# Keys 256 to 511 as differences too, two accumulation starts per eight steps, the maxima spread by ScalarE, and another order in the feed-forward part

## The diff under test

Keys 256 to 511 are also kept as differences (minus keys 512 to 767), so that six of a chunk's eight steps add onto what the score buffer holds, and only the first two open an accumulation and multiply `max_rows` in. GpSimd makes these differences in one more subtraction of 128x256 per pair; the rounded copy of the keys has 1280 columns in place of 1024, since the row maxima also need the keys 256 to 511 themselves. `max_rows` has 512 columns in place of 1024, and four ScalarE instructions fill it in place of one VectorE instruction. In the feed-forward part the gated product has three buffers in place of two, the product with the last weights runs two groups behind the gate in place of one, the first gate is computed before the last pair ends, the output of the last pair and its normalisation are moved one group earlier, and some PSUM banks are given out differently. Below is the core of the diff.

```diff
+KEY_AT = (6, 7, 0, 1, 2, 3, 4, 5)
+KEY_COLS = TOKENS + 2 * PART
...
-    key_rows = kq[:, :].rearrange("p a n -> p (a n)")[:, CH:CH + TOKENS]
+    key_rows = kq[:, :].rearrange("p a n -> p (a n)")[:, QUARTER:QUARTER + KEY_COLS]
...
-    heads = sb("heads", [PART, SETS, 2, 2, TOKENS], F32R)
-    max_rows = sb("max_rows", [PART, TOKENS], F32R)
+    keys_hi = sb("keys_hi", [PART, SETS, KEY_COLS], F32R)
+    keys_lo = sb("keys_lo", [PART, SETS, TOKENS], F32R)
+    queries_hi = sb("queries_hi", [PART, SETS, TOKENS], F32R)
+    queries_lo = sb("queries_lo", [PART, SETS, TOKENS], F32R)
+    highs, lows = [keys_hi, queries_hi], [keys_lo, queries_lo]
+    max_rows = sb("max_rows", [PART, CH], F32R)
...
-    tanh_all, h_all = ([probs_flat[:, (2 * i + q) * GT * FFN:(2 * i + q + 1) * GT * FFN] for q in range(2)]
-                    for i in range(2))
+    tanh_all = probs_flat[:, 0:GT * FFN]
+    h_all = [probs_flat[:, (1 + r) * GT * FFN:(2 + r) * GT * FFN] for r in range(3)]
...
     halves = [st[0][:, c] for c in range(2)]
-    gate_up, hT_banks = [mx, st[1]], [ms, po]
+    gate_up, hT_banks, down_banks = [mx, st[1]], [ms, halves[1]], [po, mx[:, 0], mx[:, 1]]
+    h_amax, h_recip = (halves[0][:, i * PART:i * PART + GT * FFN // BLOCK] for i in range(2))
...
-        return bass.ts((tile + HALF) % JT, PART)
+        return bass.ts(KEY_AT[tile], PART)
...
-                nc.gpsimd.tensor_tensor(key_rows[:, 0:CH], raw[0][:, CH:TOKENS], raw[0][:, 0:CH], ALU.subtract)\
-                  .then_inc(rotated, 1)
+                nc.gpsimd.tensor_tensor(key_rows[:, QUARTER:QUARTER + CH], raw[0][:, CH:TOKENS], raw[0][:, 0:CH],
+                                        ALU.subtract)
+                nc.gpsimd.tensor_tensor(key_rows[:, 0:QUARTER], raw[0][:, QUARTER:CH], raw[0][:, CH:CH + QUARTER],
+                                        ALU.subtract).then_inc(rotated, 1)
...
+        def spread_maxima(N, c):
+            filled(act, ("B", N, c))
+            if N > 0 or c > 0:
+                act.wait_ge(st_ps, STEPS * (N - 1) + (JT if c == 0 else STEPS) + 2)
+            act.wait_ge(mask_done, 1)
+            for t in range(HALF):
+                last = nc.scalar.activation(max_rows[:, bass.ts(t, PART)], ms[:, 0:PART], ACT.Copy, scale=mask[:, t:t + 1])
+            last.then_inc(ms_free, 1)
...
+                if (P, d) == (LAST_P, 0):
+                    act.wait_ge(pv_ps, STEPS * PAIRS - JT + FIRST_KEYS)
+                    act.wait_ge(key_part, 4 * PAIRS)
+                    gate_tanh(0, (0,))
...
         def group(g, q):
-            gate_tanh(g, q, (2, 3))
+            gate_tanh(g, (2, 3))
+            if g == 2:
+                normalise_y(GROUPS - 2)
+                normalise_y(GROUPS - 1)
             if g < GROUPS - 1:
...
+                gate_tanh(g + 1, (0, 1))
+            if g > 1:
+                copy_hT(g - 2)
+
+        over_pairs(pair)
+        act.wait_ge(key_sum, keys_added(PAIRS, 0))
+        act.wait_ge(pv_ps, STEPS * PAIRS)
+        gate_tanh(0, (1,))
+        over_groups(group, {4: lambda: y_evac(GROUPS - 2), 5: lambda: y_evac(GROUPS - 1)})
+        copy_hT(GROUPS - 2)
...
-                for kind, X, u in units_at(P, d):
-                    if kind == "B":
-                        spread_maxima(X, u)
...
-        def last_statistics():
-            for u in range(2):
-                accumulate(PAIRS - 1, u)
-            read_out(dve, ("O", PAIRS - 1, 1))
-            tile_statistics(BATCH - 1)
-
         quantise_weights()
         over_pairs(pair)
-        dve.wait_ge(exp_done, STEPS * PAIRS)
-        dve.wait_ge(key_sum, keys_added(PAIRS, 0))
-        dve.wait_ge(pv_ps, STEPS * PAIRS)
+        dve.wait_ge(pv_ps, STEPS * PAIRS - JT + FIRST_KEYS)
+        dve.wait_ge(key_part, 4 * PAIRS)
...
-            wait(dve, hT_ps, GT * (g - 1))
+            wait(dve, hT_ps, GT * (g - 2))
...
-                if t == 2 and g > 1:
-                    add_residual(g - 2, q)
...
+                if t == 2 and g > 2:
+                    add_residual(g - 3)
+                if g == 0 and t == 1:
+                    dve.wait_ge(key_sum, keys_added(PAIRS, 0))
+                    dve.wait_ge(pv_ps, STEPS * PAIRS)
...
+            if g < 2:
+                accumulate(PAIRS - 1, g)
+                read_out(dve, ("O", PAIRS - 1, g))
+                half_statistics(BATCH - 1, g)
             if g == 0:
...
-            if g == 1:
-                last_statistics()
-            if g == 2:
-                seed_shift(ln_rstd, batch_rows(BATCH - 1), BATCH + 2)
-                seed(ln_rstd, batch_rows(BATCH - 1))
-            if g in (3, 4):
-                for last in range(GROUPS - 2, GROUPS):
-                    (maxima_y, reciprocals_y)[g - 3](last)
-            if g in (4, 5):
-                exponents_y(GROUPS + g - 6)
-                constants_y(GROUPS + g - 6)
+            if g in (2, 3):
+                for last in (GROUPS - 2, GROUPS - 1):
+                    (maxima_y, reciprocals_y)[g - 2](last)
+            if g == 4:
+                last_exponents(GROUPS - 1)
...
-            block_scales(h_all[q], h_scale[:, q], GT * FFN // BLOCK)
-            link(scaled(h_all[q], h_all[q], GT * FFN // BLOCK))
-            link(exponents(h_all[q], h_exp[q]))
+            block_scales(h_all[g % 3], h_scale[:, q], GT * FFN // BLOCK, h_amax, h_recip)
+            link(scaled(h_all[g % 3], h_all[g % 3], GT * FFN // BLOCK, h_recip))
+            link(exponents(h_all[g % 3], h_exp[q]))
...
-                round_and_scale(h_all[q], h_exp[q], h_scale[:, q], GT * FFN // BLOCK).then_inc(h_own_done, 1)
-
-        def add_residual(g, q):
+                add_residual(g - 2)
+                round_and_scale(h_all[g % 3], h_exp[q], h_scale[:, q], GT * FFN // BLOCK).then_inc(h_own_done, 1)
+            if g == 1:
+                seed_shift(ln_rstd, batch_rows(BATCH - 1), BATCH + 2)
+                seed(ln_rstd, batch_rows(BATCH - 1))
+            if g == 3:
+                last_exponents(GROUPS - 2)
+
...
+            (k_hi, q_hi), (k_lo, q_lo) = ([t[:, P % SETS] for t in part] for part in (highs, lows))
             tile = KEY_ORDER[jt]
...
-            if tile < HALF:
-                terms += [(one_rows[:, :], max_rows[:, queries])]
+            if tile < 2:
+                terms += [(one_rows[:, :], max_rows[:, :])]
             for n, (stationary, moving) in enumerate(terms):
                 for a in range(2):
                     rows = slice(HD * a, HD * a + HD)
-                    last = mm(st[step_n % 2][:, a], stationary[rows], moving[rows], start=(n == 0 and tile < HALF),
-                              stop=(n == len(terms) - 1), skip_group_check=(tile >= HALF))
+                    last = mm(st[step_n % 2][:, a], stationary[rows], moving[rows], start=(n == 0 and tile < 2),
+                              stop=(n == len(terms) - 1), skip_group_check=(tile >= 2))
...
-                          heads[rows, N % SETS, 0, 0, bass.ts(1 - half, CH)], start=(half == 0), stop=True,
+                last = mm(banks[:, a, :], queries_hi[rows, N % SETS, bass.ts(t, PART)],
+                          keys_hi[rows, N % SETS, keys], start=(half == 0), stop=True,
...
+                if (P, d) == (LAST_P, 0):
+                    pe.wait_ge(mx_free, 16 * PAIRS)
+                    gate_and_up(0, (0,))
...
                 wait(pe, hq_done, g + 1)
-
-            transpose_h(g, q, 0)
-            transpose_h(g, q, 1)
+            if g < GROUPS - 2:
+                wait(pe, y_done, g)
+            else:
+                pe.wait_ge(h_done, GT * GROUPS - 1)
+            transpose_h(g, 0)
...
             for t in range(GT):
+                if t + 1 < GT:
+                    transpose_h(g, t + 1)
                 wait(pe, hT_done, GT * g + t + 1)
                 for c, (k0, kn) in enumerate(KSL):
                     at = (3 * t + c) * PART
-                    last = mm(halves[q][:, t * D:(t + 1) * D], hT[0:kn, at:at + PART], wdT[0:kn, c, :],
+                    last = mm(down_banks[max(0, g - GROUPS + 3)][:, t * D:(t + 1) * D], hT[0:kn, at:at + PART], wdT[0:kn, c, :],
                               start=(c == 0), stop=(c == 2))
-                if t + 2 < GT:
-                    transpose_h(g, q, t + 2)
             last.then_inc(down_ps, 1)
...
+        def group(g, q):
+
+            gate_and_up(g, (2, 3))
+            if g < 2:
+                output_projection(PAIRS - 1, g)
+            if g == 1:
+                read_out(pe, ("O", PAIRS - 1, 1))
+            if g < GROUPS - 1:
+                gate_and_up(g + 1, (0, 1))
+            if g > 1:
+                down(g - 2)
+
+        over_pairs(pair, {-2: ffn_weights})
+        pe.wait_ge(exp_done, STEPS * PAIRS)
+        pe.wait_ge(po_copied, 2 * PAIRS)
+        gate_and_up(0, (1,))
+        over_groups(group, {4: lambda: last_y(GROUPS - 2), 5: lambda: last_y(GROUPS - 1)})
+        down(GROUPS - 2)
+        down(GROUPS - 1)
```

(128 more changed lines are left out.)

## The computation

```python
# attention, on layernorm(x)
qr, kr = rotate(q), rotate(k)                      # 4 x 16 heads x 1024 x 64
probs = softmax(einsum('bhid,bhjd->bhij', qr, kr) * 64 ** -0.5)
x = x + einsum('bhij,bhjd->bhid', probs, v) @ w_out + b_out
# feed-forward part, on layernorm(x); fp4_linear rounds both operands in blocks of 16
gate, y = fp4_linear(x, w_gate), fp4_linear(x, w_up)      # 128 -> 352
x = x + fp4_linear(silu(gate) * y, w_down)                # 352 -> 128
```

## Baseline

| view | value |
|---|---|
| time, median of 3 runs | 1664.45 us |
| the profiled execution, its own time and its span | 1665.25 us, 1663.4 us |
| TensorE busy, share of the span | 1569.4 us, 94% |
| VectorE busy | 1178.7 us, 71% |
| ScalarE busy | 721.7 us, 43% |
| GpSimd busy | 1332.8 us, 80% |
| busy in the stretch from 1300 to 1400 us: TensorE, VectorE, ScalarE, GpSimd | 99.64, 73.01, 47.91, 86.20 us |
| busy in the stretch from 1600 to 1620 us: the same | 12.59, 17.24, 5.13, 12.52 us |
| the chain that ended last: TensorE, VectorE, GpSimd | 82%, 14%, 2% of the span |

### Profiler output for the unedited kernel

The page is one execution under the profiler, slowest core; times in us unless marked ns, Lnnn a source line. Parts: engine busy times, 40 slices in busy tenths (PEclk is TensorE's granted clock), DMA queues, the critical chain, the costliest instruction groups (busy, mean ns, idle before and its releaser), DMA issues.

```text
span 1663.4 us, 25122 instructions
## 1 busy us (share of the span) xinstructions
PE 1569.4 (94%) x9513; PEld 816.1 (49%) x9513; DVE 1178.7 (71%) x1440; ACT 721.7 (43%) x941; POOL 1332.8 (80%) x761
## 2 busy tenths in 40 slices
PE   3899999999999999999999999999999999997666
PEld 1345555554554554555545545555554554554445
DVE  4777776667777777767677777766777777654776
ACT  1244444544444544544444545444444544542222
POOL 4578888778888888988778888898778889865673
PEclk9799999999999999999999999999999999999797
DMA  4111111111111111111111111111111111100000
GB/s 127 43 30 42 46 46 38 46 46 44 42 27 46 46 33 46 46 38 46 46 46 41 30 43 46 33 46 46 38 45 46 45 41 33 28 16 15 13 13 26
DMA packets 69191, 67.06 MB, mean 40 GB/s; under 512 B 26512, under 2 KB 52432, under 8 KB 69072
## 3 DMA queue, kind: packets, MB, share of 16 engines
q1 hardware_dynamic: 69072, 65.46, 15.7%
HBM read 29.25 MB, written 2.62 MB: 19 GB/s over the span
## 4 chain that ended last, share of the span: by engine, by line
PE 82%; DVE 14%; POOL 2%; issue 2%; ACT 0%; DMA 0%; DVEq 0%; POOLq 0%
PE po L1085 28%; PE st L1072 20%; PE mx L1123 10%; PE ms L1108 8%; DVE negmax L821 5%; PE ms L1096 4%; PE ms L1149 4%; PE ms L1140 4%; DVE max_rows L835 3%; PE ms L1131 1%; DVE probs L778 1%; PE mx L1208 1%; DVE amax L772 1%; PE st L1208 1%; POOL psum_keys L367 1%
## 5 line engine op out<-in xcount | busy, mean ns | idle before, releaser
L821 DVE TENSOR_REDUCE negmax<-mx 128x2 f32<-128x1024 f32 x504 | 615.7, 1222 | 358.9 <-PE mx L1123 358.9
L621 ACT ACTIVATE probs<-st 128x1024 f32<-128x1024 f32 x512 | 497.0, 1022 | 487.1 <-PE st L1072 487.1
L367 POOL TENSOR_TENSOR psum_keys<-psum_keys,probs 128x1024 f32<-128x1024 f32 x256 | 608.0, 2375 | 110.6 <-ACT probs L621 90.3
L1085 PE MATMUL po<-probs,v 128*64 128x512 f32 x2048 | 495.7, 605 | 0.0
L1072 PE MATMUL st<-heads 64*128 64x512 f32 x3072 | 419.3, 391 | 0.0
L1072 PEld LDWEIGHTS st<-heads 64*128 64x128 f32 x3072 | 289.7, 185 | 59.3 <-issue 2.4
L1085 PEld LDWEIGHTS po<-probs,v 128*64 128x64 f32 x2048 | 124.3, 136 | 255.8 <-issue 146.9
L1123 PE MATMUL mx<-heads 64*128 64x512 f32 x1008 | 239.5, 471 | 9.6 <-DVE negmax L821 3.6
L367 POOL TENSOR_TENSOR psum_keys<-probs 128x1024 f32<-128x1024 f32 x64 | 152.0, 2375 | 58.5 <-ACT probs L621 58.5
L1123 PEld LDWEIGHTS mx<-heads 64*128 64x128 f32 x1008 | 94.5, 184 | 196.2 <-issue 117.3
L498 POOL TENSOR_TENSOR kq<-kq 128x1024 f32<-128x1024 f32 x64 | 152.1, 2376 | 39.8 <-DMA kq<-sin_part 39.7
(11 more groups left out here) (145 smaller groups left out, 1228.5 us busy)
## 6 DMA issues: line engine op xcount, KB each, us to landing
kq<-sin_part SPq DMA_DIRECT2D x256, 128.0 KB, 2.4
rsum<-recips SPq DMA_DIRECT2D x128, 128.0 KB, 3.0
wqkv<-in_L_attn_w_qkv_dram SPq DMA_DIRECT2D x32, 192.0 KB, 2.8
resid<-in_L_attn_x_dram SPq DMA_DIRECT2D x4, 512.0 KB, 8.5
wout<-in_L_attn_w_out_dram SPq DMA_DIRECT2D x32, 64.0 KB, 2.6
out_dram<-resid SPq DMA_DIRECT2D x8, 256.0 KB, 2.3
sums<-sums_kept SPq DMA_DIRECT2D x64, 4.0 KB
spread<-sums SPq DMA_DIRECT2D x64, 4.0 KB, 1.6
```

The source lines that it names most:

```text
L367: nc.gpsimd.tensor_tensor(psum_keys[:, c], first, probs[:, (STEPS * P + i) % RING], ALU.add)\
L621: nc.scalar.activation(probs[:, step_n % RING], st[step_n % 2][:, :], ACT.Exp, scale=SCALE)\
L821: nc.vector.tensor_reduce(negmax[:, t // HALF, :, t % HALF, half], banks[:, :], AX.X, ALU.max, negate=True)\
L1085: last = mm(po[HD * a:HD * a + HD, :], v[:, P % 2, KEY_ORDER[jt], HD * a:HD * a + HD], probs[:, step_n % RING, a], start=(jt == 0), stop=( ...
```

## A guess before measuring

TensorE was taken to bound attention and VectorE to be busiest in the feed-forward part. 1664.4 us less 30 in attention and 12 in the feed-forward part gave 1622 us, between 1609 and 1638 in 8 of 10 cases.

## Timing with the edit

The kernel now needs 2.5% less time.

The changed kernel takes 1622.84 us (median of 4 runs, 1622.47 to 1623.7) beside 1664.42 us for the kernel before on the same chip: a ratio of 0.9754, 95% interval 0.9737 to 0.9771. The profiled execution has a span of 1621.1 us against 1663.4 us, 42.3 us less. This is the first part of the page after: busy time of each engine, share of the span and instructions.

The account below looks back on a forecast made before the run.

Parts of the forecast that it names:

- The bound in attention: Attention: TensorE sets the pace, busy 99.64 of 100 us; GpSimd has 13.8 us of slack in 100, ScalarE is half idle.
- The forecast's way to a slower kernel: GpSimd becomes the bound by adding 46 us, exponentials standing still, for about 1668 us; chance of slower 0.03.
- The product's 30 us: Attention: two of four step pairs lose the `max_rows` product, 0.47 us each, 0.94 us from each of 32 head pairs.
- VectorE's spreading "off TensorE's path": Attention: VectorE loses its instruction filling `max_rows`, which stood off TensorE's path; no gain was counted for it.
- The feed-forward part's 12 us: Feed-forward part, VectorE busiest: two stalls where the chain leaves VectorE, 19.4 and 11.5 us, shrink by 12 us together.
- first stall: Feed-forward, 1527.43 to 1546.80 us, GpSimd's rounding and the last output: 19.4 us should shrink, the gate's 8 us remaining.
- second stall: Feed-forward, 1583.35 to 1594.80 us, GpSimd's rounding again: 11.5 us should shrink, as the normalisation starts a group earlier.

## Afterwards

### Why the prediction was right, and where its terms were off

**The outcome.** The kernel became 41.6 us faster, where 42 were forecast (30 in attention, 12 in the feed-forward part). TensorE, which sets the pace in attention, was relieved twice, and VectorE, which sets it in the feed-forward part, is kept waiting less. Each part was measured alone: with the second half of the products with `max_rows` removed, 14.1 us; with the spreading of the maxima (the filling of `max_rows`) moved from VectorE to ScalarE, 10.3 us; with the feed-forward part reordered, 14.8 us. They add to 39.2 us. Each has an interval of some 2.5 us to both sides, so the remaining 2.4 us show nothing.

**The bound in attention: right.** The forecast took TensorE as the limit, since it is busy for 99.64 of 100 us. From 640 to 740 us each piece of the chain after is TensorE's, and 19 us more of work on GpSimd and 77 us more on ScalarE in the whole kernel cost nothing that shows. GpSimd stayed off the path of attention even when that ran 43 us faster still. The forecast's way to a slower kernel, GpSimd as the bound at about 1668 us, was added up from 46 us, which is 1.4 us per pair of heads in all and not, as it says, 1.4 us more than is saved; nothing came near it.

**The product's 30 us: the mis-sized step.** The forecast priced a pair of steps with and without the product by their lengths in the chain, 1.86 and 1.39 us, and took the 0.47 us as nearly all on the path. The removal alone brought the end of attention forward by 15.0 us, half of that. The other half goes into a wait. TensorE fills one pair of banks, `mx`, twice per pair of steps (with the plain scores of the next pair of heads), and in between VectorE must take a row maximum of 1.22 us out of it. The long steps cover this, the short ones end sooner, and the second fill starts 0.05 us after VectorE's reduction. The forecast's comparison stopped one piece too early: the piece behind the steps is 0.23 us in the one case and 0.41 to 0.45 us in the other, so from the first fill to the projection behind the second it is 2.50 against 2.24 us. With the reduction cut to half its columns, the wait vanished, the two cases were 0.45 us apart, and the kernel took 1579.73 us in place of 1622.84. So the product costs TensorE about what was forecast, and the kernel gets back half of it.

**VectorE's spreading "off TensorE's path": wrong.** It was put at nothing, and with it alone moved to ScalarE the kernel was 10.3 us faster. VectorE takes its instructions in program order; the spreading waited for TensorE's transpose, and the next row maximum, which must empty TensorE's `mx` banks, stood behind it. The chain before showed it, 0.69 us of `max_rows` and 1.14 us of row maximum between a transpose and the next maxima product, 2.40 us from the transpose to the projection, where it is 2.24 us with the spreading on ScalarE. At 64 such places, two per pair of heads, that is 10.2 us.

**The feed-forward part's 12 us: right for the first stall, wrong for the second, too small in all.** The forecast had both of VectorE's stalls shrink, by 12 us together; the stretch behind the last exponential shrank by 16.5 us. The first stall gave 10.9 us: from group 0 to group 1 the distance fell from 26.7 to 15.8 us, and the output of the last pair no longer stands behind the product of group 0 in the chain, as forecast. The second stall gave 0.1 us: from group 3 to group 4 it is 17.7 us after 17.8 us. VectorE is idle there for 2.7 us in place of 5.9, but one of its instructions takes 3.27 us in place of 0.43 while GpSimd rounds. What was not forecast is 6.3 us gained between groups 4 and 6, and smaller changes both ways that took back 0.8 us. In the whole stretch VectorE's idle time fell by 12.5 us and its busy time by 4.0 us. The largest part of the latter is 3.4 us in the scale of each group's blocks, 674 ns before and 250 ns after; the change moved its source from SBUF to PSUM, which is the likely cause and was not tried by itself.

So the sum came out within 1 us by luck: a term too large by 15 us met one of 10 us that was taken as nothing and one too small by 4.5 us. That the total agreed says little about its terms.

### What to carry to other kernels

When work is taken from an engine that is busy all the time, follow the chain from one fixed landmark to the next one common to both cases, not only through the pieces that shrink: a bank that another engine must empty in between can be the second limit, hidden a few tenths behind the first. A small instruction of an engine with time to spare can be on the path when it waits for the bound engine and something that the bound engine needs stands behind it in program order; another engine can take it at a higher price (here 1.14 us in place of 0.69 us) and the kernel still wins. Where two terms of a sum are untested, measure each alone, since their errors can cancel.

### What was not expected of the hardware

A simple operation of VectorE with a scalar, source and target in SBUF, was held until an instruction of GpSimd ended. VectorE and GpSimd in the changed kernel, by their timelines:

```profile
1549.20 0.43 DVE L815 TENSOR_SCALAR y_exp<-y_exp 128x512 f32<-128x512 f32 x1
...
1557.04 3.27 DVE L815 TENSOR_SCALAR y_exp<-y_exp 128x512 f32<-128x512 f32 x1
```
```profile
1556.66 3.37 POOL L390 TENSOR_TENSOR probs<-probs,first_sum 128x1408 f32<-128x1408 f32 x1
1560.11 2.65 POOL L391 TENSOR_TENSOR probs<-probs,h_scale 128x1408 f32<-128x1408 f32 x1
```

The same instruction takes 0.43 us, and 3.27 us when it starts 0.38 us after one of GpSimd's: it ends 0.28 us after that one does. This is the wait of 3.16 us from group 3 to group 4; VectorE counts as busy in it. The Trainium skill, page "SBUF — State Buffer", section "Who interferes with whom", says that VectorE in a mode that takes both its ports and GpSimd share a port pair, and that the one which comes first keeps it for its whole instruction. The trace agrees as to who waits and for how long, by the 3.27 us; in which mode the instruction ran it does not show.

In the kernel before, the same happened to the scale of a group's 88 blocks. In four of the eight groups it took 0.20 to 0.21 us; in the other four it started during an instruction of GpSimd on 512 or 1408 columns, took 0.53 to 2.19 us and ended 0.06 to 0.07 us after GpSimd's. The worst of them, VectorE and GpSimd:

```profile
1640.91 2.19 DVE L773 TENSOR_SCALAR h_scale<-amax 128x88 f32<-128x88 f32 x1
```
```profile
1640.45 2.58 POOL L384 TENSOR_TENSOR probs<-probs,h_scale 128x1408 f32<-128x1408 f32 x1
```

With its source in PSUM it took 0.25 us in all eight groups, though in six of them it started during such an instruction of GpSimd. The run with the other order of the feed-forward part alone shows the same 249 ns. That the source is the cause was not tried by itself.
